# Attention's product with V: zero-padded 128-column weights replaced by 32-column weights, four heads in turn

**Profile.** The page is one execution under the profiler, slowest core; times in us unless marked ns, Lnnn a source line. Parts: engine busy times, 40 slices in busy tenths (PEclk is TensorE's granted clock), DMA queues, the critical chain, the costliest instruction groups (busy, mean ns, idle before and its releaser), DMA issues. The chain is left out here.

```text
span 3523.7 us, 35905 instructions
## 1 busy us (share of the span) xinstructions
PE 2638.4 (75%) x10577; PEld 1670.9 (47%) x10577; DVE 2204.6 (63%) x2430; ACT 999.8 (28%) x1600; POOL 1071.8 (30%) x582
## 2 busy tenths in 40 slices
PE   7999366666666666667469779699999769369992
PEld 3444122222222222225345357589889657258881
DVE  5777599999999999996610053467667521211113
ACT  4444222222222222222011021355555221012220
POOL 1112475555555555550210010300000012233334
PEclk9999678888788888788779989799999879679996
DMA  3443755445544456525520145953251431356776
GB/s 137 162 157 126 250 160 150 134 141 190 168 159 146 134 150 188 175 95 179 219 106 24 56 172 203 268 143 71 62 125 51 174 113 46 117 202 240 243 242 230
DMA packets 252369, 537.85 MB, mean 153 GB/s; under 512 B 20564, under 2 KB 83300, under 8 KB 251588
## 3 DMA queue, kind: packets, MB, share of 16 engines
q1 hardware_dynamic: 240084, 494.68, 43.9%
q0 software_dynamic: 12144, 41.43, 3.1%
HBM read 376.46 MB, written 159.57 MB: 152 GB/s over the span
## 5 line engine op out<-in xcount | busy, mean ns | idle before, releaser
L672 PE MATMUL scan_ps_y<-scan_hc,scan_ident 128*128 128x512 f32 x1024 | 666.6, 786 | 397.5 <-DVE scan_hc L635 397.1
L611 DVE TENSOR_TENSOR_SCAN scan_h<-scan_decay,scan_inp 128x1024 f32<-128x1024 f32 x256 | 865.5, 3385 | 36.3 <-POOL scan_inp L596 36.3
L596 POOL TENSOR_TENSOR scan_inp<-scan_du,scan_b_bc 128x1024 f32<-128x1024 f32 x256 | 692.1, 2711 | 546.3 <-DVE scan_h L611 492.4
L672 PEld LDWEIGHTS scan_ps_y<-scan_hc,scan_ident 128*128 128x128 f32 x1024 | 212.8, 228 | 713.8 <-DVE scan_hc L635 543.1
L582 ACT ACTIVATE scan_decay<-scan_delta,scan_a_cur 128x1024 f32<-128x1024 f32 x256 | 293.7, 1148 | 889.2 <-DVE scan_h L611 889.2
L1398 PE MATMUL att_ps_o<-att_pT,att_v 128*128 128x128 f32 x2304 | 304.3, 278 | 0.0
L635 DVE TENSOR_TENSOR scan_hc<-scan_h,scan_ps_c 128x1024 f32<-128x1024 f32 x256 | 303.4, 1190 | 0.0
L1398 PEld LDWEIGHTS att_ps_o<-att_pT,att_v 128*128 128x128 f32 x2304 | 281.9, 194 | 1.3 <-issue 0.6
L1433 ACT ACTIVATE att_p<-att_sm,att_low 128x128 f32<-128x128 f32 (+7 forms) x256 | 198.8, 777 | 183.0 <-DVE att_low L1470 137.2
L1498 DVE COPY att_pT<-att_ps_t 128x512 f32<-128x512 f32 (+3 forms) x256 | 151.3, 591 | 128.0 <-PE att_ps_t L1384 125.4
L1470 DVE CUSTOM_DVE_ANT_0 att_sm<-att_ps_s,att_mask 128x128 f32<-128x128 f32 (+7 forms) x256 | 192.3, 751 | 48.1 <-PE att_ps_s L1371 47.9
(11 more groups left out here) (277 smaller groups left out, 4135.6 us busy)
## 6 DMA issues: line engine op xcount, KB each, us to landing
scan_b_bc<-s_b SPq DMA_DIRECT2D x256, 512.0 KB, 8.9
att_q<-s_q SPq DMA_DIRECT2D x32, 512.0 KB, 13.2
att_kT<-s_k SPq DMA_DIRECT2D x32, 512.0 KB, 14.8
s_xs<-att_zeros POOLq DMA_DIRECT2D x31, 512.0 KB, 12.1
moe_xs<-s_xs SPq DMA_DIRECT2D x31, 512.0 KB, 3.7
moe_wg<-in_wg SPq DMA_DIRECT2D x31, 512.0 KB, 3.9
moe_wu<-in_wu SPq DMA_DIRECT2D x31, 512.0 KB, 4.8
moe_wd<-in_wd SPq DMA_DIRECT2D x31, 512.0 KB, 5.5
```

What stands on the lines that cost most here:

```text
L596: nc.gpsimd.tensor_tensor(inp[:, n % R, :], du[:, b, :], b_bc[:, k, :], ALU.mult).then_inc(inp_ok, 1)
L611: nc.vector.tensor_tensor_scan(h[:, n % NH_, :], decay[:, n % R, :], inp[:, n % R, :], 0.0, ALU.mult, ALU.add).then_inc(scan_ok, 1)
L672: last = nc.tensor.matmul(ps_y[:, b, half * 512:half * 512 + 512], ident[:, :], hc[:, n % R, half * 512:half * 512 + 512], start=(n == 0), ...
```

**Timings so far.**

| | us |
|---|---|
| median of 3 runs | 3526.39 |
| lowest, highest | 3526.03, 3532.5 |
| span of the profiled execution | 3523.7 |
| TensorE matmul busy, whole span | 2638.4 (75%) |
| VectorE busy | 2204.6 (63%) |
| ScalarE busy | 999.8 (28%) |
| GpSimd busy | 1071.8 (30%) |

**Computes.**

```python
q, k, v = (qkv[0], qkv[1], qkv[2])
att = jnp.einsum('bhqd,bhkd->bhqk', q, k) / math.sqrt(HEAD_DIM)
causal = jnp.triu(jnp.ones((s, s), dtype=bool), k=1)
att = jnp.where(causal[None, None, :, :], jnp.float32(-1000000000.0), att)
att = jax.nn.softmax(att, axis=-1)
out = jnp.einsum('bhqk,bhkd->bhqd', att, v)
```

**Change tried.** The padded V goes, with its zeroing and its copies on GpSimd. The product takes its weights, 128 x 32, straight from the loaded V, and writes each head into that head's 32 partitions of PSUM. The four heads of a query tile are multiplied together, key block by key block with the heads innermost, once the fourth has been transposed and copied; eight buffers in place of two hold the transposed probabilities. Waits are counted per query tile in place of per unit, and the exponential waits for the copy of the transposed block in place of the product.

```diff
--- before.py
+++ after.py
@@ -1257,6 +1257,7 @@
     U = B * UB
     LATE = NQT // 2 * UQ
     NORM = 4
+    NPT = 2 * HG
     SCALE = 1.0 / float(HD) ** 0.5
     HIGH = 3.0e38
     Z_ROWS = 2 * P
@@ -1266,11 +1267,10 @@
         q = s.sb("q", [P, B, HG, L])
         kT = s.sb("kT", [P, B, HG, L])
         v_rows = s.sb("v_rows", [P, B, NQT, P])
-        v = s.sb("v", [P, B, NQT, HG, P])
         sm = s.sb("sm", [P, R, L])
         low = s.sb("low", [P, R])
         p = s.sb("p", [P, R, L])
-        pT = s.sb("pT", [P, 2, NQT, P])
+        pT = s.sb("pT", [P, NPT, NQT, P])
         total = s.sb("total", [P, NORM, HG])
         oT = s.sb("oT", [P, 2, P])
         rec = s.sb("rec", [P, 2, HG])
@@ -1279,7 +1279,7 @@
         ps_s = s.ps("ps_s", [P, NS, L])
         ps_t = s.ps("ps_t", [P, 2, 4, P])
         ps_o = s.ps("ps_o", [P, 2, 512])
-        v_zero, v_ok, oT_ok, o_full = (s.sem(n) for n in ("v_zero", "v_ok", "oT_ok", "o_full"))
+        oT_ok, o_full = (s.sem(n) for n in ("oT_ok", "o_full"))
         consts, s_full, low_ok, exp_ok, t0_full, t1_full, e0_ok, e1_ok, pv_ok, rec_ok, norm_ok, z_ok = (s.sem(n) for n in (
             "consts", "s_full", "low_ok", "exp_ok", "t0_full", "t1_full", "e0_ok", "e1_ok", "pv_ok", "rec_ok", "norm_ok", "z_ok"))
         w_in = s.sem("w_in")
@@ -1332,26 +1332,10 @@
 
         @block.gpsimd
         def _(pool):
-            nc.gpsimd.memset(v[:, :, :, :, :], 0.0).then_inc(v_zero, 1)
             nc.gpsimd.memset(zeros[:, :, :], 0.0).then_inc(z_ok, 1)
-            pool.wait_ge(v_zero, Z + 1)
-
-            def place(group, b):
-
-                s.hold(pool, g_in[b], Z + (group + 1) * G_LOADS * 16)
-                for h in range(HG):
-                    c = slice(h * HD, (h + 1) * HD)
-                    nc.gpsimd.tensor_copy(v[:, b, :, h, c], v_rows[:, b, :, c]).then_inc(v_ok, 1)
-
-            for b in range(B):
-                place(0, b)
-
             pool.wait_ge(z_ok, Z + 1)
             with pool.Fori(0, N_TILES * SLOT_TILE // Z_ROWS) as i:
                 nc.gpsimd.dma_start(rows(a["s_xs"], i * Z_ROWS, Z_ROWS), zeros[:, :, :]).then_inc(z_out, 16)
-            with pool.Fori(1, NHG) as i:
-                for b in range(B):
-                    place(i, b)
             pool.wait_ge(z_out, N_TILES * SLOT_TILE // Z_ROWS * 16)
 
         @block.tensor
@@ -1377,26 +1361,25 @@
                     pe.wait_ge(exp_ok, Z + i * U + u + R + 1)
                     for half in range(t // 4 + 1):
                         if half == 0:
-                            pe.wait_ge(e0_ok, Z + i * U + u)
+                            pe.wait_ge(e0_ok, Z + i * U + u + R)
                         else:
                             pe.wait_ge(e1_ok, Z + late(i, u))
                         for k in range(4 * half, min(4 * half + 4, t + 1)):
                             last = nc.tensor.transpose(ps_t[:, half, k % 4, :], p[:, u % R, k * P:(k + 1) * P], ident[:, :])
                         last.then_inc((t0_full, t1_full)[half], 1)
 
-                def weigh(u):
-                    b, t, h = unit(u)
-                    if h == 0:
-
-                        pe.wait_ge(norm_ok, Z + (i * B + b) * NQT + t + NORM - 1)
-                        if t == 0:
-                            pe.wait_ge(v_ok, Z + (i * B + b + 1) * HG)
-                    pe.wait_ge(e0_ok, Z + i * U + u + 1)
+                def weigh(n):
+                    b, t = n // NQT, n % NQT
+
+                    pe.wait_ge(norm_ok, Z + i * B * NQT + n + NORM - 1)
+                    pe.wait_ge(e0_ok, Z + i * U + (n + 1) * UQ + R)
                     if t >= 4:
-                        pe.wait_ge(e1_ok, Z + late(i, u) + 1)
+                        pe.wait_ge(e1_ok, Z + late(i, n * UQ) + UQ)
                     for k in range(t + 1):
-                        last = nc.tensor.matmul(ps_o[:, t % 2, 0:P], v[:, b, k, h, :], pT[:, u % 2, k, :],
-                                                start=(h == 0 and k == 0), stop=(h == HG - 1 and k == t))
+                        for h in range(HG):
+                            c = slice(h * HD, (h + 1) * HD)
+                            last = nc.tensor.matmul(ps_o[c, t % 2, 0:P], v_rows[:, b, k, c], pT[:, (n * UQ + h) % NPT, k, :],
+                                                    start=(k == 0), stop=(k == t))
                     last.then_inc(pv_ok, 1)
 
                 def turn_back(n):
@@ -1409,11 +1392,11 @@
                     if u + AHEAD + 1 < U:
                         score(u + AHEAD + 1)
                     turn(u)
-                    if u:
-                        weigh(u - 1)
-                    if u >= UQ and u % UQ == 2:
+                    if u >= UQ and u % UQ == 0:
+                        weigh(u // UQ - 1)
+                    if u >= UQ and u % UQ == 3:
                         turn_back(u // UQ - 1)
-                weigh(U - 1)
+                weigh(U // UQ - 1)
                 turn_back(U // UQ - 1)
 
         @block.scalar
@@ -1429,13 +1412,13 @@
                     if h == 0:
                         act.wait_ge(norm_ok, Z + (i * B + b) * NQT + t + 1)
                     act.wait_ge(low_ok, Z + i * U + u + NS + 1)
-                    act.wait_ge(pv_ok, Z + i * U + u + 1)
+                    act.wait_ge(e0_ok, Z + i * U + u + 1)
                     nc.scalar.activation(p[:, u % R, 0:keys], sm[:, u % R, 0:keys], ACT.Exp, bias=low[:, u % R:u % R + 1],
                                          scale=-1.0, accum_out=total[:, t % NORM, h:h + 1]).then_inc(exp_ok, 1)
 
                 def read_out(n):
 
-                    act.wait_ge(pv_ok, Z + i * U + (n + 1) * UQ + R)
+                    act.wait_ge(pv_ok, Z + i * B * NQT + n + 1 + 2)
                     nc.scalar.copy(oT[:, n % 2, :], ps_o[:, n % 2, 0:P]).then_inc(oT_ok, 1)
 
                 for u in range(AHEAD):
@@ -1447,9 +1430,9 @@
                     if t >= 4:
 
                         act.wait_ge(t1_full, Z + late(i, u) + 1)
-                        act.wait_ge(pv_ok, Z + i * U + u + R - 1)
-                        nc.scalar.copy(pT[:, u % 2, 4:t + 1, :], ps_t[:, 1, 0:t - 3, :]).then_inc(e1_ok, 1)
-                    if u >= UQ and u % UQ == 1:
+                        act.wait_ge(pv_ok, Z + i * B * NQT + u // UQ + 1)
+                        nc.scalar.copy(pT[:, u % NPT, 4:t + 1, :], ps_t[:, 1, 0:t - 3, :]).then_inc(e1_ok, 1)
+                    if u >= UQ and u % UQ == 2:
                         read_out(u // UQ - 1)
                 read_out(U // UQ - 1)
 
@@ -1457,7 +1440,8 @@
         def _(dve):
             nc.vector.nop().then_inc(low_ok, NS)
             nc.vector.nop().then_inc(norm_ok, NORM)
-            nc.vector.nop().then_inc(pv_ok, R)
+            nc.vector.nop().then_inc(pv_ok, 2)
+            nc.vector.nop().then_inc(e0_ok, R)
             dve.wait_ge(consts, Z + 32)
             with dve.Fori(0, NHG) as i:
 
@@ -1494,8 +1478,8 @@
                     n = min(t + 1, 4)
 
                     dve.wait_ge(t0_full, Z + i * U + u + 1)
-                    dve.wait_ge(pv_ok, Z + i * U + u + R - 1)
-                    nc.vector.tensor_copy(pT[:, u % 2, 0:n, :], ps_t[:, 0, 0:n, :]).then_inc(e0_ok, 1)
+                    dve.wait_ge(pv_ok, Z + i * B * NQT + u // UQ + 1)
+                    nc.vector.tensor_copy(pT[:, u % NPT, 0:n, :], ps_t[:, 0, 0:n, :]).then_inc(e0_ok, 1)
                     if u >= UQ and u % UQ == 3:
                         normalise(u // UQ - 1)
                 normalise(U // UQ - 1)
```

**Outcome.** Faster: a run takes 1.7% less time than it did.

The change takes the kernel from 3529.06 us (median of 4 runs, the three above and one more) to 3468.8 us (3466.68 to 3474.89, 4 runs): 60 us less, ratio 0.9829, 95% interval 0.9815 to 0.9843. The forecast was 3458 us.

The account below looks back on a forecast made before the run. The prediction took TensorE to set attention's pace before the change, with VectorE's work above TensorE's after it. Sum: 3526 - 80 (stage) + 12 (start) = 3458 us, range 3400 to 3545.

Parts of the forecast that it names:

- this overlap: TensorE's products in attention: four neighbours in different columns and partitions overlap, one starting each 0.04 to 0.05 us.
- the strongest way to a slower kernel: TensorE's 32-column products don't overlap, keep 256 us; shape changes cost 10 to 20, start 12: about 3553 us; slower 0.18.
- the products' new price: TensorE's 2304 product records in attention: about 105 us in place of some 256 us, 150 us less.
- Changing between tile shapes: On TensorE in attention: 128 changes between tile shapes give back some 10 us of the products' gain.
- The forecast's 370 us for TensorE: TensorE's work in the attention stage after the change: some 370 us, beneath VectorE's.
- VectorE's 383 us and some ten more as a floor: VectorE's work in attention stays: 192 + 21 + 151 + 19 = 383 us, plus some ten for reciprocals; TensorE falls beneath it.
- the stage therefore ends at 430 us: Attention stage: with TensorE and VectorE exchanging tiles unit by unit, it takes about 430 us, 80 less.
- 12 us on the zero stores: Kernel start: 16 MB of zero stores no longer wait for the first loads and delay them by 12 us.
- The halving: Kernel start: an even share would double the loads' last some 25 us; half taken, 12 us, as loads are queued first.

**Why the prediction was right in its direction and near in its time.**

**The main cause.** The kernel is 60 us faster because products of four neighbouring heads, each in its own 32 columns of TensorE's array and its own 32 partitions of PSUM, run at the same time. A record starts every 27 ns on average in place of 111, while each takes some 275 ns as before. With the same 32-column products taken one head after another, the only edit being the order of two loops, the kernel took 3581 us in place of 3469 and the attention stage 559 us in place of 446. So the overlap is worth 113 us of that stage. Separate columns and separate PSUM partitions go together here, so no run tells which of the two allows it. The forecast named this overlap, and named its absence as the strongest way to a slower kernel; both hold, though the absence measured 3581 us where 3553 was forecast. The Trainium skill, "TensorE: Matmul & The Clock Gate", section "Part 3: Packing small matmuls — row/col tiling", lists 2.38 times for three column tiles with 512 moving columns. This trace agrees in kind and shows more: 111 / 27 = 4.1 times for four column tiles with 128 moving columns.

**The step that was mis-sized: the products' new price.** The forecast took 40 to 50 ns a record and 105 us for all 2304. Measured are 27 ns, that is some 62 us: by the starts of the records the products got 194 us cheaper rather than 150. Two things took a part back. Changing between tile shapes cost some 16 us by an estimate from the gaps at both ends of the bursts, where the forecast had 10. And TensorE's other work got longer: its transposes were busy 193 us in place of 174, its scores 144 in place of 136, at a mean granted clock of 0.92 in place of 0.97. TensorE's busy time in the stage fell by 113 us, from 490 to 377. The forecast's 370 us for TensorE lies close to that, but it came from too small a gain and no loss at the clock.

**The step that failed: VectorE's 383 us and some ten more as a floor.** The forecast said that TensorE sinks beneath VectorE's work and that the stage therefore ends at 430 us. The groups' busy times do add up to that, but neighbours on VectorE overlap (a bound and the read of its result, a bound and a copy), and the window over the whole stage has VectorE busy only 354 us before and 348 us after. It was no floor of 394 us. The stage ended at 446 us with no engine full: TensorE 377 us busy, VectorE 348 us. That 430 was near is luck: two errors cancel. The forecast held back 60 us of TensorE's gain for a floor that was set too high and not reached, and it didn't see the cost that the next paragraph tells.

**What the forecast left out: the new order of work costs about 100 us.** Before, each unit's product ran right behind the next unit's transposes, and VectorE's bounds and copies went on beside it. After, four units' products come in one burst. With 128-column weights in the new order, that is with no overlap at all, the stage took 613 us against 513 before the change, and VectorE waited 210 us for transposes in place of 125; single waits of it were 4.6 us and longer. Cutting each burst into four parts, one behind each of the next four units' transposes, brought the stage back to 529 us. So the stage's account is: + 100 us for the order, - 54 us because 32-column products already overlap a little where one head follows another (613 to 559), - 113 us for the full overlap (559 to 446); together some - 67 us. The account depends on its order: the 100 us are what the new order costs with the long bursts of full-width products, and what it still costs with short ones was not measured.

**What remains of the burst.** With the products now short, a burst of 64 records lasts 1.95 us. With the product cut to the first key block, 48 us less for TensorE, the stage was 25 us shorter, at a granted clock of 0.86 in place of 0.92. With VectorE's copies cut as well, 77 us less for VectorE, another 44 us, at 0.89. So both engines are on the path for a part of the time; how large each part is, these runs don't show, as the clock moved with them. The two exchange tiles through few buffers: the half of PSUM that takes the transposes has to be copied out before the next unit's transposes can start, and the transposes waited 36 us for these copies in place of 1. Whether the spread order would also help the 32-column products wasn't tried.

**The start: the size was near, the way to it was not.** The forecast put 12 us on the zero stores that no longer wait for the loads. The first score came 37.3 us after the first load's issue in place of 26.7, 10.6 us later, and with the stores held back it was at 27.0 us again, with the kernel at 3458.25 us. So the stores are the cause, and holding them back cost the stage nothing (446.3 us against 446.1). But the forecast took it that the loads fill the DMA engines at 239 GB/s, that the zeros are over 60 us of work at that rate, and that half of an even share is lost. Alone, the stores took 43 us, and with both streams the engines moved 409 GB/s. The loads lost almost nothing at first (2.02 MB in 10 us in place of 2.10) and then fell to 0.64 MB in 10 us in place of 2.39, far less than an even share. The halving had no measurement behind it, and that it came out near is luck. By the trace the first score waits for the small load of the identity matrix. That load was issued 18.1 us after the first load in place of 15.0, and took 18.8 us to land in place of 11.4.

**What to carry to other kernels.**

Matmuls with few output features can share TensorE if neighbours in program order go to different column groups and different PSUM partitions; the innermost loop must run over the groups, since the same instructions in the other loop order cost 112 us and left the kernel slower than before the change. Grouping work so that this becomes possible makes bursts, and a burst starves the engine that feeds on what TensorE does between: measure the new order with the old instruction before crediting the new instruction, and spread the burst where it is long. Take an engine's floor from its busy time over the whole stage, not from the sum of its groups, and look at what a removed wait sets free: here 16 MB of stores that ran ahead of the loads on which all waited, and that one wait gave back 10 us.

**What the runs showed of the hardware that was not expected.**

- Narrow matmuls overlap fully, weight loads included: 64 weight loads of 110 ns each lay within 1.69 us in the kernel after, beside the 64 products.

```profile
2515.70 1.69 PEld L1381 LDWEIGHTS att_ps_o<-att_pT,att_v_rows 128*32 128x32 f32 x64 [0.20 <-ACT att_pT L1434]
```

- Narrow weights alone bring little. Head by head, neighbours of one head start 109 ns apart against 111 ns at full width. The mean of 90 ns in a burst of 64 comes from the three changes of head.

- Going from 128-column to 32-column weights and back costs 0.09 us on the way in and 0.17 us on the way out to a score, read from the starts of neighbouring records. The kernel that takes the heads one after another has the same gaps.

- TensorE's granted clock, as a mean over the stage, fell from 0.97 to 0.92 (0.86 with the product cut to one block). It was at its lower level, 1.2 GHz, for some 73 us of the stage in place of 36. It fell mostly at the end of each group, where TensorE stands idle for 3.7 us in both kernels ahead of the next group's first score. Then TensorE has only small units, and in the kernel after the clock took longer to rise again: 17 us behind the first group in place of 10. Two stretches of 10 us each from 0.5 us ahead of the second group's first score, after and then before:

```profile
2348.00:2358.00 10.00, 7.42 (x26) 4.34 (x26) 4.86 (x23) 5.45 (x17) 0.00 (x0) 0.50 0.96 202
2358.00:2368.00 10.00, 8.81 (x56) 5.49 (x60) 7.54 (x23) 4.77 (x14) 0.00 (x0) 0.68 1.03 210
```

```profile
2360.00:2370.00 10.00, 7.73 (x30) 6.45 (x31) 5.04 (x23) 5.60 (x18) 0.00 (x0) 0.52 1.00 209
2370.00:2380.00 10.00, 9.81 (x76) 8.56 (x75) 8.76 (x28) 5.75 (x16) 0.00 (x0) 1.00 1.04 211
```

What this lower clock costs was not measured by itself and is part of the 446 us.
